# Fetching one gather column in 112 by row transfers of SyncE in a two-layer graph network

### What does this kernel compute?

```python
z_src = z[src]                      # one row of z for each of 200,000 edges
a = z_src @ blk[0] + z_dst @ blk[K] + ex @ w_e + ...
att = jnp.where(a > 0, a, SLOPE * a)
m = jax.ops.segment_max(att, dst, num_segments=N)
expv = jnp.exp(att - m[dst])
denom = jax.ops.segment_sum(expv, dst, num_segments=N)
w = expv / denom[dst]
msg = w[:, None] * (z_src + ez)
return jax.ops.segment_sum(msg, dst, num_segments=N)
```

### What was edited?

In 13 of the 14 rounds of 14 macros, the second macro's eighth column is no longer gathered by GpSimd (the gathers of that macro are seven, and its last one counts twice on the semaphore). Instead SyncE loads the 128 ids of that column into one row, reads them four at a time into registers, and issues one row DMA of 66 elements for each, 12 in each of ten macros and 4 or 8 around them, into `row_z`, a buffer of its own. ScalarE then copies `row_z` into the slot of the macro, and VectorE waits for this copy in that macro. The branch `far == 1` (destinations far apart) is given a like path.

```diff
+ROWS_IN, ROWS_OUT = (0, 0, 8, 8, 8, 8, 8, 8, 8, 8, 4, 4, 4, 4), (0, 0) + (4,) * 12
+        row_z = ea_sb[:, 2, 0, :]
...
+            def load_ids(it):
+                at = slice(...) if isinstance(it, int) else bass.ds((it * U + 1) * ME, ME)
+                    sp.dma_start(row_ids, src[at].rearrange("(a p g) -> a p g", a=1, g=G)[:, :, G - 1]).then_inc(r_ids, 16)
+
+            def fetch_rows(p0, n):
+                for p in range(p0, p0 + n, 4):
+                    rows = nc.values_load_multi_w_load_instructions(
+                        row_ids[0:1, p:p + 4], [mybir.EngineType.SP], min_val=0, max_val=NODES - 1)[1]
+                    for u in range(4):
+                        sp.dma_start(row_z[p + u:p + u + 1, :], z_dram[bass.ds(rows[u], 1), :]).then_inc(r_land, 16)
+
-            def update_rows(it, q):
+            def update_rows(it, q, fetch=None):
                 m = it * U + q
                 row = row_of(m)
                 sp.dma_start(tab[0:W, :], tab_dram[bass.ds(row, W), :]).then_inc(f_rows, 16)
+                if fetch is not None:
+                    fetch_rows(sum(ROWS_IN[:fetch]) + sum(ROWS_OUT[:fetch]), ROWS_IN[fetch])
                 sp.wait_ge(f_tabn, m + 1)
+                sp.sem_inc(s_held[1], 1)
                 sp.dma_start(tab_dram[bass.ds(row, W), :], tab[0:W, :]).then_inc(f_tabs, 16)
+                if fetch is not None:
+                    fetch_rows(sum(ROWS_IN[:fetch + 1]) + sum(ROWS_OUT[:fetch]), ROWS_OUT[fetch])
                 sp.wait_ge(f_tabs, m * 16 + 16)
                 sp.sem_inc(s_held[1], 1)
...
-                with sp.Fori(1, NM // U) as it:
+                with sp.Fori(1, NM // U - 1) as it:
                     for q in range(U):
                         load_t(it, q)
-                        update_rows(it, q - 3)
+                        if q == 0:
+                            load_ids(it + 1)
+                        if q == 2:
+                            sp.wait_ge(r_ids, it * 16 + 16)
+                            sp.sem_inc(s_held[1], 1)
+                            sp.wait_ge(r_copy, it + 1)
+                            sp.sem_inc(s_held[1], 1)
+                        update_rows(it, q - 3, q)
...
-                for g in range(LG + 1 if last else G):
+                n_col = LG + 1 if last else G - 1 if by_rows else G
+                for g in range(n_col):
...
-                        ).then_inc(s_zg[s], 16 * (G - LG) if last and g == LG else 16)
+                        ).then_inc(s_zg[s], 16 * (G - n_col + 1) if g == n_col - 1 else 16)
...
+            def copy_rows(it):
+                act.wait_ge(r_land, it * (16 * P))
+                act.wait_ge(s_zfree, it * U + 2)
+                a_.activation(zg[:, 1, G - 1, 0:ZW + 1], row_z, ACT.Copy).then_inc(r_copy, 1)
...
-            def masks(it, q):
+            def masks(it, q, first=False):
...
+                if q == 1 and not first:
+                    dve.wait_ge(r_copy, it + 1)
```

More of the change, by code:

```diff
@@ L57 @@
 FAR_ROW = float(1 << 20)
+ROWS_IN, ROWS_OUT = (0, 0, 8, 8, 8, 8, 8, 8, 8, 8, 4, 4, 4, 4), (0, 0) + (4,) * 12
+assert sum(ROWS_IN) + sum(ROWS_OUT) == P
 FIRST = MS[0] + 1
@@ L156, in gnn_kernel @@
         ea_sb = sb("ea_sb", [P, 4, G, EW])
+        row_z = ea_sb[:, 2, 0, :]
+        row_ids = ea_sb.rearrange("p s g c -> p (s g c)")[0:1, 3 * G * EW:3 * G * EW + P].bitcast(I32)
         sj_all = sb("sj_all", [P, NT + G], BF16)
@@ L290, in gnn_kernel @@
         s_idx = sem("s_idx")
-        s_held = [sem(f"s_held{k}") for k in range(4)]
+        s_held = [sem(f"s_held{k}") for k in range(3)]
         s_pool = sem("s_pool")
@@ L294, in gnn_kernel @@
         s_dve3 = sem("s_dve3")
-        s_dve4 = sem("s_dve4")
-        s_dve5 = sem("s_dve5")
         s_act = sem("s_act")
@@ L340, in gnn_kernel @@
         s_rows = sem("s_rows")
+        r_ids = sem("r_ids")
+        r_land = sem("r_land")
+        r_copy = sem("r_copy")
         s_mask = sem("s_mask")
@@ L369, in gnn_kernel @@
         f_tabs = sem("f_tabs")
-        f_link = [sem(f"f_link{k}") for k in range(5)]
+        f_link = [sem(f"f_link{k}") for k in range(4)]
         s_res = sem("s_res")
@@ L520, in load_t @@
                              ).then_inc(f_trow[q % 2], 16)
-            def update_rows(it, q):
+            def load_ids(it):
+                at = slice((it * U + 1) * ME, (it * U + 2) * ME) if isinstance(it, int) else bass.ds((it * U + 1) * ME, ME)
+                with nc.allow_non_contiguous_dma(reason="one id in eight"):
+                    sp.dma_start(row_ids, src[at].rearrange("(a p g) -> a p g", a=1, g=G)[:, :, G - 1]).then_inc(r_ids, 16)
[6 more added lines that the diff above has]
+            def update_rows(it, q, fetch=None):
                 m = it * U + q
@@ L531, in _ @@
             with sp.If(far == 0):
+                load_ids(1)
                 for q in range(U):
                     load_t(0, q)
+                    if q == 3:
+                        sp.wait_ge(r_ids, 16)
+                        fetch_rows(0, ROWS_IN[2] + ROWS_OUT[2])
                     if q >= 3:
-                        update_rows(0, q - 3)
-                with sp.Fori(1, NM // U) as it:
+                        update_rows(0, q - 3, q)
+                with sp.Fori(1, NM // U - 1) as it:
                     for q in range(U):
                         load_t(it, q)
-                        update_rows(it, q - 3)
+                        if q == 0:
[6 more added lines that the diff above has]
+                        update_rows(it, q - 3, q)
+                last = NM // U - 1
+                for q in range(U):
+                    load_t(last, q)
+                    update_rows(last, q - 3)
                 for q in range(3):
@@ L542, in _, with far_macro @@
             with sp.If(far == 1):
-                with sp.Fori(0, NM) as m:
+                def far_macro(m):
                     c0 = sp.snap(sp.value_load(cum_i[0:1, bass.ds(m, 1)], min_val=0, max_val=NM * NB))
@@ L558, in _ @@
                         sp.sem_inc(s_held[1], 1)
+                sp.sem_inc(r_copy, 2)
+                with sp.Fori(0, U) as m:
+                    far_macro(m)
+                with sp.Fori(1, NM // U) as it:
+                    load_ids(it)
+                    sp.wait_ge(r_ids, it * 16)
+                    sp.sem_inc(s_held[1], 1)
+                    sp.wait_ge(s_zfree, it * U + 2)
+                    sp.sem_inc(s_held[1], 1)
+                    for p in range(0, P, 4):
+                        rows = nc.values_load_multi_w_load_instructions(
+                            row_ids[0:1, p:p + 4], [mybir.EngineType.SP], min_val=0, max_val=NODES - 1)[1]
+                        for u in range(4):
+                            sp.dma_start(zg[p + u:p + u + 1, 1, G - 1, 0:ZW + 1], z_dram[bass.ds(rows[u], 1), :]
+                                         ).then_inc(r_land, 16)
+                    sp.wait_ge(r_land, it * (16 * P))
+                    sp.sem_inc(r_copy, 2)
+                    with sp.Fori(0, U) as q:
+                        far_macro(it * U + q)
             for c in range(NB // CZ):
@@ L628, in _, with gather @@
             pool.wait_ge(s_zst, 16 * (NB // CZ))
-            def gather(it, s, last=False):
+            def gather(it, s, by_rows=False, last=False):
                 pool.wait_ge(s_zg_used, it * SL + s + 1)
@@ L639, in gather @@
                         in_offset=bass.IndirectOffsetOnAxis(ap=idx[0:n, s, g:g + 1], axis=0)
-                        ).then_inc(s_zg[s], 16 * (G - LG) if last and g == LG else 16)
-            with pool.Fori(0, NM // SL - 1) as it:
+                        ).then_inc(s_zg[s], 16 * (G - n_col + 1) if g == n_col - 1 else 16)
+            for it in range(2):
                 for s in range(SL):
                     gather(it, s)
-            for s in range(SL):
-                gather(NM // SL - 1, s, s == SL - 1)
+            with pool.Fori(1, NM // U - 1) as it:
+                for q in range(U):
+                    gather(it * 2 + q // SL, q % SL, by_rows=q == 1)
+            for q in range(U):
+                gather(NM // SL - 2 + q // SL, q % SL, by_rows=q == 1, last=q == U - 1)
         @block.scalar
@@ L836, in act_step @@
                     exps(it, q - 1)
+                if q == 0 and not first:
+                    copy_rows(it)
             with act.If(far == 0):
+                act.sem_inc(r_copy, 1)
                 for q in range(U):
@@ L1668, in window_sums @@
                 m = it * U + q
-                link = Chain(dve, f_link[4], m * 2)
+                link = Chain(dve, f_link[2], m * 2)
                 window = banks[2 + q % 2]
@@ L1689, in dve_step @@
             def dve_step(it, q, first=False):
-                masks(it, q)
+                masks(it, q, first)
                 if not first or q >= 1:
@@ L1720, in _ @@
                         c1 = dve.snap(dve.value_load(cum_i[0:1, bass.ds(m + 1, 1)], min_val=1, max_val=NM * NB))
```

(6 more changed lines are left out.)

### What does the profiler show before the change?

The page is one execution under the profiler, slowest core; times in us unless marked ns, Lnnn a source line. Parts: engine busy times, 40 slices in busy tenths (PEclk is TensorE's granted clock), DMA queues, the critical chain, the costliest instruction groups (busy, mean ns, idle before and its releaser), DMA issues.

```text
span 5479.3 us, 59828 instructions
## 1 busy us (share of the span) xinstructions
PE 2327.6 (42%) x12446; PEld 1906.2 (35%) x12447; DVE 3026.7 (55%) x9415; ACT 2171.7 (40%) x8940; POOL 3021.2 (55%) x3157
## 2 busy tenths in 40 slices
PE   3445444554554555555787322222222222222222
PEld 1334333443443454454686322222222222222222
DVE  8555444454454455555675355555555555555556
ACT  2566665665555545542103122222222222222222
POOL 6556565555555554545511366666666666666662
PEclk6555555555555555555558655555555555555555
DMA  8333222232232233233321011111111111111112
GB/s 219 109 110 80 70 63 62 68 71 59 68 71 65 63 71 71 64 70 68 82 60 30 17 31 29 30 30 29 30 30 29 30 30 30 30 30 29 30 30 64
DMA packets 726909, 308.31 MB, mean 56 GB/s; under 512 B 661869, under 2 KB 662029, under 8 KB 726480
## 3 DMA queue, kind: packets, MB, share of 16 engines
q1 hardware_dynamic: 612608, 160.26, 14.6%
q0 software_dynamic: 100032, 105.80, 8.6%
q10 hardware_dynamic: 13968, 39.17, 2.1%
HBM read 206.21 MB, written 98.73 MB: 56 GB/s over the span
## 4 chain that ended last, share of the span: by engine, by line
another core or an unknown queue 25%; issue 25%; DVE 25%; ACT 12%; PE 10%; DVEq 2%; DMA 0%; POOL 0%; SPq 0%; ACTq 0%; POOLq 0%
PE half_banks L958 6%; DVE work L1304 4%; ACT ohp L710 3%; ACT ohj L712 3%; ACT z_sb L694 3%; DVE oh_all L1228 2%; DVE work L1661 2%; DVE work L1653 2%; ACT half_banks L817 2%; DVE zg L1317 1%; DVEq L1293 1%; PE half_banks L1105 1%; DVE tab L1679 1%; DVE half_banks L1672 1%
## 5 line engine op out<-in xcount | busy, mean ns | idle before, releaser
L599 POOL DMA_INDIRECT sorted_dram<-ea_sb,idx x1563 | 1518.9, 972 | 1216.4 <-ACT ea_sb L702 757.9
L637 POOL DMA_INDIRECT zg<-z_dram,idx x1563 | 1482.6, 949 | 970.5 <-issue 903.7
L958 PE MATMUL half_banks<-z_sb,zg 128*128 128x65 f32 x4736 | 1008.9, 388 | 899.6 <-DVE work L1304 620.0
L958 PEld LDWEIGHTS half_banks<-z_sb,zg 128*128 128x128 f32 x4736 | 970.1, 301 | 1050.5 <-DVE zg L1317 835.5
L1304 DVE TENSOR_TENSOR work<-work,half_banks 128x65 f32 x2368 | 513.0, 217 | 1075.6 <-remote 869.1
L1116 PE MATMUL low_banks<-ident,f_top 128*80 128x128 f32 x196 | 85.3, 435 | 1471.0 <-DVE f_top L1664 1454.0
L710 ACT ACTIVATE ohp<-trow,zg 128x128 bf16<-128x128 f32 x1568 | 478.8, 386 | 399.3 <-remote 310.9
L694 ACT ACTIVATE z_sb<-z_sb 128x98 f32<-128x98 f32 x1568 | 422.9, 271 | 504.9 <-DVE z_sb L1246 254.7
L817 ACT ACTIVATE half_banks<-half_banks,f_s 128x80 f32<-128x80 f32 x1568 | 358.6, 316 | 617.1 <-issue 470.6
L1116 PEld LDWEIGHTS low_banks<-ident,f_top 128*80 128x80 f32 x196 | 27.9, 142 | 1509.0 <-DVE f_top L1664 1491.4
L712 ACT ACTIVATE ohj<-trow,zg 128x98 bf16<-128x98 f32 x1568 | 463.7, 364 | 142.7 <-issue 140.7
(11 more groups left out here) (288 smaller groups left out, 3332.5 us busy)
## 6 DMA issues: line engine op xcount, KB each, us to landing
z_sb<-sorted_dram SPq DMA_DIRECT2D x592, 132.0 KB
ea_sb<-in_edge_attr_dram SPq DMA_DIRECT2D x195, 256.0 KB
sorted_dram<-ea_sb,idx POOLq DMA_INDIRECT x1563
zg<-z_dram,idx POOLq DMA_INDIRECT x1563
sorted_dram<-big_b ACTq DMA_DIRECT2D x4, 3333.0 KB
sorted_dram<-big_b ACTq DMA_DIRECT2D x4, 3069.0 KB
f_t<-t_dram SPq DMA_DIRECT2D x196, 40.0 KB
sorted_dram<-big_b ACTq DMA_DIRECT2D x4, 1353.0 KB, 10.5
```

Of the source, the lines that this page charges most:

```text
L599: g_.indirect_dma_start(out=sorted_dram[BUF[c]][:, :], out_offset=bass.IndirectOffsetOnAxis(ap=idx[0:n, m % 4, g:g + 1], axis=0), in_=ea_s ...
L637: g_.indirect_dma_start(out=zg[0:n, s, g, 0:ZW + 1], out_offset=None, in_=z_dram[:, :], in_offset=bass.IndirectOffsetOnAxis(ap=idx[0:n, s, ...
L958: ins = t_.matmul(banks[4 + n % 2][:, u * AW:(u + 1) * AW], oh_step[:, n % 2, u, :], es_sb[:, n % 4, u, 0:AW], start=True, stop=True)
```

### How fast was the old version?

| | before |
|---|---|
| median of 3 runs | 5464.54 us |
| the profiled execution's own time | 5481.26 us |
| its span | 5479.3 us |
| GpSimd busy | 3021.2 us (55%) |
| VectorE busy | 3026.7 us (55%) |
| ScalarE busy | 2171.7 us (40%) |
| TensorE busy, mean granted clock | 2327.6 us (42%), 0.546 |
| gathers from `z_dram` (line 637) | 1563, 949 ns each, from 2984.8 to 5395.5 us |

### What was predicted before the run?

The prediction took the joint pace of gathers and compute chain, 12.06 us a macro, as the bound. 5464.5 - 16 (freed gathers) + 2 gave about 5451 us, range 5438 to 5500 us.

### Faster or slower?

The kernel now needs 6.9% more time.

| | before | after |
|---|---|---|
| median of 8 runs | 5465.41 us | 5847.47 us (5833.18 to 5865.51) |
| ratio, 95% interval | | 1.0693 (1.0674 to 1.0712) |
| the profiled execution's own time | 5481.26 us | 5859.97 us |
| its span | 5479.3 us | 5858.1 us |
| GpSimd busy | 3021.2 us | 3011.6 us |

A forecast was written before the change was run, and what follows sets the result against it.

The forecast's parts named there:

- what a row costs SyncE: Ahead of the store of `tab`: eight rows, as two loads of four ids and eight issues, take SyncE 3 to 4 us.
- just fits: Eight rows, at 3 to 4 us, fit into SyncE's wait of 4.1 us a macro for VectorE ahead of the store.
- The 1.12 us: SyncE's time for a register load with a DMA, without gathers beside it (5397.59 to 5398.71).
- Four rows behind the store: After SyncE's store of `tab`, four rows fall into the time in which the store lands.
- The description of the pace: Gathers and compute chain together take 12.06 us a macro; neither 10.0 us of gathers nor 8.8 us of compute alone bounds.
- The freed gather: One GpSimd gather less in one macro of 14, 13 in all, saves 13 x 1.25 = 16 us.
- ScalarE's copy: The copy and VectorE's wait on it cost a fraction of a microsecond in each round, a few in all.
- The way to slower: SyncE doesn't fit: rows delay `tab` 0.5 us in some 150 macros, 75 us more, about 5524 us; slower had chance 0.27.

### Why was the prediction wrong?

**The main cause.** SyncE became the bound. The kernel is 382 us slower (ratio 1.0693) because SyncE, which loads and stores the `tab` window of each macro in order, now spends some 12.4 us on the twelve row fetches of a macro (12 x 1.035), where a whole macro took 12.1 us. With one DMA of 128 consecutive rows in place of the id reads and row DMAs, and all else of the change left in, the kernel took 0.9936 of the time of before. The store and the next load of `tab` go out late (in the macro at 4162 us the store went out 5.6 us after its data was ready), and VectorE waited 638.8 us for that load in the trace of the changed kernel (3200 to 5600 us), while SyncE's own wait for VectorE ahead of the store shrank from 629.4 us (3200 to 5400 us, before) to 28.4 us.

**The step that failed: what a row costs SyncE.** The prediction put eight rows at 3 to 4 us, which "just fits" into a wait of 4.1 us. It took that from one register load with one DMA, 1.12 us, and guessed the rest. With two gathers a macro in place of eight, four rows took 3.3 us (1.75 us to read and check four ids, 1.51 us for four issues), so eight take 6.6 us. With all the gathers running they take longer still: over 1576 rows of the changed kernel's trace, a row took 1.035 us of SyncE's stream, 8.3 us for eight. The wait ahead of the store was 4.1 us.

**A second part of the same step: a price measured where the chip was quiet.** The 1.12 us came from the tail of the kernel, where no gather runs. In the stage itself the same pair of DMAs stands 3.54 us apart in the kernel before:

```profile
4010.18 0.69 SPq L519 DMA_DIRECT2D f_t<-t_dram  x1
4013.72 0.00 SPq L525 DMA_DIRECT2D tab<-tab_dram  x1
```

With six of the eight gathers of each macro left out, the median register move of SyncE fell from 691 to 29 ns and the whole kernel from 5465.68 to 4853.0 us. Rows of the stretch with gathers would have said that eight rows cost far more than 4 us. In the changed kernel with two gathers a macro a row cost 0.816 us, and a round of 14 macros took 166.2 us, less than the 169.2 us of the kernel before. The difference in the price of a row, 0.22 us for 128 rows, is 28 us of the 29.8 us by which a round became longer. By these traces the loss needs both, the added instructions and their stretching (the longer steps beside running gathers); their shares were not measured apart.

**Four rows behind the store** were taken to be free, in the shadow of the landing. In the macro at 4162 us they, with their id reads, keep SyncE from 4171.30 to 4175.27 us, some 4.0 us; the wait for the landing of the store is 1.35 us in the kernel before (the median step at that wait). They push the next load of `tab` out.

**What the prediction didn't have at all: the end of the loop.** The first macro of a round takes 19.4 us instead of 12.3. SyncE's branch back to the loop's start is followed by its next instruction about 2.5 us later, where it was 0.3 us; a second step of 2.5 to 2.8 us stands 6 us behind it, ahead of the next store; and the packets of instruction fetch rose from 226 to 341. The loop body of SyncE grew from about 250 to over 900 instructions. The long branch is already there in two kernels with shorter bodies: with only the id reads in it (about 540) and with only the row DMAs (about 520) it takes 2.5 us or more in most rounds, the first macro 16.7 and 16.8 us, and the fetch packets are 302 in each; with the one DMA (about 260) it is 0.3 us, 12.4 us and 232 packets. The Trainium skill, Advanced Engine Details and Errata, section ISA Cache, gives an instruction cache of 32 KB in two lines of 256 instructions; the traces agree in so far as the long branch shows with bodies of some 520 instructions and more, and not with some 260. Of the 7 us about 4 come back in the next two macros. No run changed the body's length and nothing else, so this share is read from the traces and not shown by a run.

**What held.** The description of the pace was right: gathers and chain together take 12.06 us a macro, and neither alone is the bound. With two gathers a macro, a macro takes 8.9 us, where the prediction had read 8.77 us for the chain alone. The freed gather was put at 16 us; with the one DMA in place of the rows the kernel gained 35 us (23 to 47), so 16 us lies outside the interval, and where the rest comes from stays open. No wait for ScalarE's copy shows in VectorE's waits. The way to slower was named rightly, that SyncE doesn't fit and `tab` comes late, but sized at 0.5 us in 150 macros; it was 3.3 us in the eight twelve-row macros of a round and 7 us at its end.

**Ruled out.** The transfers themselves, as the main cause: with all 1664 row DMAs issued, but from a register already loaded, the kernel took 1.0008 of before. The id reads alone: 0.9982. Each half nearly fits into SyncE's slack, the whole doesn't. Stretching by the gathers without the added instructions: with two gathers a macro the changed kernel was still 497 us slower than the kernel before with two gathers. A cost in proportion to the rows: with 96 of the rows, eight a macro, the ratio was 1.0306 where 1.050 would be in proportion, and as this is far from nothing, the allowance is less than eight rows. The Trainium skill, DMA: Bandwidth & Descriptors, section Issuing engines are not separate DMA queues, says that the time to initiate a DMA is usually small beside the DMA itself. Here the initiation is what counts, as there are 128 in a round and one engine does them in order: a row of 264 bytes cost SyncE 0.44 us to issue and 0.38 us to read its id (means over 1518 rows with two gathers a macro), and its packet took 16 ns on a DMA engine (median). Its time from issue to landing is not in the trace.

### What carries over to other kernels?

Before giving an idle engine many small DMAs, count its instructions for one of them (read, check, address, issue) and take their price from the stretch in which they will run, not from a quiet tail. An engine that waits on a hand-over in every iteration has a budget of that wait, and here the cost was small up to it and most of the added work beyond (2.2 us for 3.3 us); two halves that are nearly free each say nothing about the whole. Moving 1% of the gathers, each of which costs its engine 1.25 us for 128 rows to an engine that needs 0.8 us for one row isn't won back here unless all of it is hidden; and unrolling it into a loop can lengthen the loop's branch too.

### What did the hardware show that was not expected?

While gathers with indirect DMAs run, many of SyncE's instructions go in steps of about 0.70 us, even register moves (median 691 ns, and 29 ns with two gathers a macro). In the kernel before 745 steps of 0.66 to 0.74 us stand between 3200 and 5385 us; 717 of them start between 3 and 12 us after the first gather of a macro, none in the first 3 us, and with two gathers a macro there is none. VectorE is held in the same stretches: the window's matmuls in the kernel before end at 4009.04 us by the trace, and VectorE, which waits for them alone, starts its sums at 4013.81 us:

```profile
4006.72 2.32 PE L1124 MATMUL low_banks<-zg,work 128*80 128x68 f32 x16
```

After the last gather the same wait ends within 0.2 us (matmuls to 5397.89 us, sums from 5398.01 us). From the end of these matmuls to the start of the sums it is 4.7 us in the kernel before and 0.2 us with two gathers a macro (medians, the ends of matmuls being modelled). So the gathers hold back semaphores or the engines that read them as well as SyncE. Which of the gathers' traffic does it, descriptors, data or completions, was not tried and stays open.
